# The weighted values of a group of query tiles: three parts over three turns, or all in one

## The chip, the cores and the metric

The kernel runs on the 8 cores of one Trainium2 chip, every core with the same program and its own data. The metric is the time of one execution in microseconds (us) on the device, that of the slowest core. Several executions are timed; one further execution is recorded by the hardware profiler, and all rows below come from its slowest core.

## The reference

One transformer layer on `x` of shape (4, 1024, 128): causal attention with 16 heads of 64, a residual layer norm, a mixture of 16 experts (the best 2 per token) with a shared expert, and a second residual layer norm. What the change touches is inside the attention:

```python
q = einsum('bse,hde->bhsd', x, Wq) + bq          # k and v alike
scores = einsum('bhsd,bhtd->bhst', q, k) / 8     # future positions masked
att = softmax(scores, axis=-1) / 8
z = einsum('bhst,bhtd->bhsd', att, v)            # the "weighted values"
z = z.reshape(b, s, h * dh)
return z @ proj
```

The reshape doesn't bring the heads back beside the positions: 512 rows of the output depend on 8 heads alone. So a core can take one batch entry and half of the heads and finish its 512 tokens by itself.

## The kernel before

**Tiling.** A core has 8 heads, as 4 pairs (`NPAIR`), and 1024 positions, as 8 query tiles of 128 (`QT`). A *step* `g` is one query tile of one pair (32 steps), a *turn* is one head of one step (64 turns, two to a step). Query tile `qt` of a pair sees `qt + 1` key tiles, so a score row is 128 wide in the first two turns of a pair and 1024 in the last two.

**One turn.** The five engines run their own instruction lists, and semaphores alone tie them together. For turn `t`, in the order of each list:

- TensorE: `scores(t)` (line 504, and 508 for the causal mask) into `ps_s`; `transposes(t - 4)` (line 522) of the finished probabilities into `ps_t`; then the weighted values that fall due; then one piece of shared work, if the turn has one: a projection of queries, keys or values (line 442), an output projection (line 552) and others.
- VectorE: `maxima(t)` (line 812), its share of the evacuation of `ps_t` to `pt` (line 690), the reciprocal of the row sums of the turn before (line 817), halves of projections.
- ScalarE: its share of the evacuation (line 688), `exponentials(t)` (line 712) into a ring of probabilities, first halves of projections, and `take_z` (line 725), which moves a finished group from `ps_z` to `zt`.
- GpSimd: scales the probabilities (line 338), and later splits expert weights.
- SyncE: issues DMAs. Once the four groups of a pair are in `zt`, four of them bring `zt` to `zs` for the output projection.

`ps_s` has one area for each of the two heads, so `scores(t)` waits for the exponentials of turn `t - 2`, which read the same area. `ps_t` has two banks in turn, so a transposition into one waits for the copy out of it.

**Weighted values.** Two steps (four turns) are a *group* `gm`, 16 groups in all, four to a pair (`m` = 0 to 3). With `m` the group has `2m + 2` key tiles, and for each key tile two matmuls (one a head), 64 columns of `v` against up to 256 query columns. The profile records each of these matmuls as two, so a group is 8, 16, 24 or 32 records for `m` = 0 to 3. `V_AT` says in which turns they are issued, and the loop in `weighted_values` cuts the key tiles into `V_PARTS` parts; the first part holds the waits (all copies of the group into `pt`, and `ps_z` free), and the last one signals `pv_done`, for which `take_z` waits in the same turn's place on ScalarE:

```python
for _gm in range(GROUPS - 1):
    for _part in range(V_PARTS):
        V_AT.setdefault(min(4 * _gm + V_LAG + _part, TURNS + 1), []).append((_gm, _part))
...
for kt in range(part * (2 * m + 2) // V_PARTS, (part + 1) * (2 * m + 2) // V_PARTS):
```

The three parts of a group thus lie in turns `4 gm + 8`, `+ 9` and `+ 10`; for `m` = 0 the first of them is empty. The largest group of a pair (`m` = 3) falls on turns 4 to 6 of the next pair, where score rows are 384 and 512 wide and transpositions are one or two a turn. The last group (15) is issued after the last turn, all parts in a row.

**The end of attention.** Turns 64 to 67 hold no scores. They hold the last transpositions and evacuations, group 14 (turns 64 and 65), the transposition of the router's weights (line 573) and the first three `gate_up` (line 442) with their `silu` on ScalarE (line 742) and `gated` on VectorE (line 910). `transposes(61)` to `(63)` come in turns 65 to 67. After them follow group 15 and the expert layers.

Of the kernel before, what the change touches and what calls it, by code (L numbers as in the profile page):

```python
# [49 lines left out]
DIRECT = QT // 2  # L50
T_LAG = 4
V_LAG = 8
V_PARTS = 3
LAST_TURN = TURNS + T_LAG
WGU_STEPS = [STEPS - QT + k for k in (-1, 0, 0, 1, 2, 3, 4, 5, 6)]
V_TURNS = [0, 1, 2, 3, 4, 5, 5, 6]
# [10 lines left out]
# [3 lines that stand above are left out]
# [37 lines left out]
def at_least(engine, semaphore, value):  # L107

    if value > 0:
        engine.wait_ge(semaphore, value)  # L110
# [8 lines left out]
def layer(nc, d, out):  # L119
    with ExitStack() as ctx:  # L120
# [151 lines left out]
        with nc.Block() as block:  # L272
# [165 lines left out]
            def _(pe):  # L438
# [87 lines left out]
                def weighted_values(gm, part):  # L526

                    n, m = divmod(gm, MT)
                    if part == 0:
                        copied = T_OF[n * QT + 2 * m + 1, 1][-1] // 2 + 1  # L530
                        pe.wait_ge(evac_act, copied)
                        pe.wait_ge(evac_dve, copied)
                        if n == 0:
                            pe.wait_ge(m_freed, M_OF["v", QT - 1] + 1)
                        at_least(pe, z_done, gm)
                    for kt in range(part * (2 * m + 2) // V_PARTS, (part + 1) * (2 * m + 2) // V_PARTS):
                        i0 = max(kt - 2 * m, 0)
                        for h in range(2):
                            cols = slice(n * P + h * DH, n * P + (h + 1) * DH)
                            last = nc.tensor.matmul(ps_z[h * DH:(h + 1) * DH, i0 * P:2 * P],  # L540
                                                    v[:, kt, cols],
                                                    pt[:, h, gm % 2, kt, i0:2, :].rearrange("p i q -> p (i q)"),
                                                    start=kt == 0, stop=kt == 2 * m + 1)
                    if part == V_PARTS - 1:
                        last.then_inc(pv_done, 1)
# [40 lines left out]
                def gate_up(q):  # L586
                    c, k = FFN[q]
                    if q == 0:

                        pe.wait_ge(exp_done, 2 * STEPS)  # L590
                        pe.wait_ge(wgu_split, NT)
                    if k == 0:
                        pe.wait_ge(m_freed, M_OF["xT", c * TT + TT - 1] + 1)
                    at_least(pe, su_done, q + 1 - FFN_RING)
                    tokens = slice(c * CHUNK, (c + 1) * CHUNK)
                    for which, bank in enumerate(ffn_banks(q)):
                        last = three_products(bank, [wgu[:, i, which, HIDDEN[k], :] for i in range(2)],
                                              [xn[:, i, tokens] for i in range(2)])
                    last.then_inc(gu_done, 1)
# [34 lines left out]
                for turn in range(LAST_TURN):  # L634
# [8 lines left out]
                    if turn in FFN_TURNS:  # L643
                        gate_up(FFN_TURNS.index(turn))
                for part in range(V_PARTS):
                    weighted_values(GROUPS - 1, part)
# [46 lines left out]
            def _(act):  # L693
# [22 lines left out]
                def take_z(gm):  # L716

                    n, m = divmod(gm, MT)
                    act.wait_ge(pv_done, gm + 1)
                    if m == 0:  # L720
                        at_least(act, z_moved, n * 64)
                    rows = 2 * P // H
                    dst = zt[:, :].rearrange("p (o q i) -> p o q i", o=2, q=HP)[:, :, :, m * rows:(m + 1) * rows]
                    src = ps_z[:, 0:2 * P].rearrange("p (i q o) -> p o q i", q=HP, o=2)
                    nc.scalar.copy(dst, src).then_inc(z_done, 1)
# [32 lines left out]
                for turn in range(LAST_TURN):  # L758
# [13 lines left out]
                    for gm, part in V_AT.get(turn, ()):  # L772
                        if part == V_PARTS - 1:
                            take_z(gm)
# [285 lines left out]
```

## Time and profile before

| | |
|---|---|
| timed executions | 200.7, 201.41, 201.87 us (median 201.41) |
| profiled execution, span of the slowest core | 200.2 us (all cores: 197.2 to 200.2) |
| TensorE matmul busy | 184.0 us, 92% of the span |
| VectorE / ScalarE / GpSimd busy | 118.9 / 106.0 / 81.0 us |
| mean granted TensorE clock of the slowest core | 0.986 |

The profiled execution's own time is given as its span, from the first to the last instruction of its slowest core; the median of the timed executions is 1.2 us above it. Engines overlap, so their busy times don't add up to the span. The records of matmuls overlap too (each ends when its result is out, and the next starts before that), so the distance from one start to the next is what a matmul costs.

### The profile page before, as it was taken

The numbers are of one execution on the slowest core, as the hardware profiler recorded it, in microseconds if no ns is written. First come the engines' busy times: TensorE is split into PE (matmuls) and PEld (weight loads), VectorE is DVE, ScalarE is ACT, GpSimd is POOL, SyncE is SP. The second block draws the span as 40 slices with busy tenths as digits, with TensorE's granted clock in tenths as the row PEclk, the third lists the DMA queues.
The fourth block names the chain that finished last, engine by engine and source line by source line (L and its number), as shares of the span: only waits on it lengthen the run. The fifth ranks groups of instructions, "written<-read, shape, count | busy, mean of one in ns | idle before, by whom it ended". The sixth has DMA issues, their size and how long they took to land.

```text
span 200.2 us, 4499 instructions; the slowest of 8 cores (197.2 to 200.2 us)
## 1 busy us (share of the span) xinstructions
PE 184.0 (92%) x1228; PEld 132.8 (66%) x1228; DVE 118.9 (59%) x316; ACT 106.0 (53%) x242; POOL 81.0 (40%) x120
## 2 busy tenths in 40 slices
PE   6399999999999999999999999989989999977790
PEld 2175667676756867675786766658657778978580
DVE  0438877855547568563756957476871436426663
ACT  0543467777646766775667666455786322063200
POOL 4483424345353442513255286986782000100032
PEclk9999999999999999999999999999999999996997
DMA  4879970861926940291693039160000032000010
GB/s 118 231 245 202 224 225 10 177 141 35 224 60 106 216 101 3 50 226 43 116 221 89 0 65 227 25 108 3 2 0 0 3 58 51 2 0 0 0 29 26
DMA packets 18583, 18.32 MB, mean 92 GB/s; under 512 B 9984, under 2 KB 11904, under 8 KB 18560
## 3 DMA queue, kind: packets, MB, share of 16 engines
q1 hardware_dynamic: 18272, 17.77, 39.0%
q10 hardware_dynamic: 288, 0.27, 0.4%
q8 instruction: 11, 0.18, 0.4%
q14 instruction: 12, 0.10, 0.2%
HBM read 4.14 MB, written 0.26 MB: 22 GB/s over the span
## 4 chain that ended last, share of the span: by engine, by line
PE 85%; issue 4%; DVE 3%; ACT 3%; DMA 2%; POOL 0%; SPq 0%; POOLq 0%; DVEq 0%; ACTq 0%
PE ps_s L504 19%; PE ps_z L540 19%; PE ps_t L522 16%; PE ps_s L442 9%; PE ps_m L442 6%; PE ps_t L626 4%; PE ps_m L552 4%; PE ps_s L508 2%; DMA raw<-xT 2%; PE ps_z L442 1%; PE ps_s L458 1%; PE ps_s L609 1%; PE ps_t L458 1%; PE ps_z L609 1%; ACT bv L742 1%
## 5 line engine op out<-in xcount | busy, mean ns | idle before, releaser
L338 POOL TENSOR_SCALAR probs<-probs,rinv 128x128 f32<-128x128 f32 (+7 forms) x64 | 47.7, 746 | 66.5 <-DVE rinv L817 66.5
L812 DVE TENSOR_REDUCE negmax<-ps_s 128x1 f32<-128x128 f32 (+7 forms) x64 | 48.4, 755 | 33.2 <-PE ps_s L508 32.8
L712 ACT ACTIVATE probs<-ps_s,negmax 128x128 f32<-128x128 f32 (+7 forms) x64 | 47.6, 743 | 24.2 <-DVE negmax L812 23.4
L504 PE MATMUL ps_s<-k,q 128*128 128x512 f32 (+3 forms) x176 | 45.4, 369 | 0.9 <-ACT probs L712 0.7
L522 PE MATMUL ps_t<-ident,probs 128*128 128x128 f32 x288 | 42.8, 275 | 0.8 <-ACT pt L688 0.6
L540 PE MATMUL ps_z<-pt,v 128*64 128x256 f32 (+1 forms) x320 | 40.2, 371 | 0.6 <-DVE pt L690 0.4
L504 PEld LDWEIGHTS ps_s<-k,q 128*128 128x128 f32 x176 | 28.5, 189 | 14.2 <-issue 11.4
L688 ACT COPY pt<-ps_t 128x512 f32<-128x512 f32 (+3 forms) x48 | 25.5, 531 | 22.8 <-PE ps_t L522 22.6
L522 PEld LDWEIGHTS ps_t<-ident,probs 128*128 128x128 f32 x288 | 30.8, 141 | 2.0 <-issue 1.5
L690 DVE COPY pt<-ps_t 128x128 f32<-128x128 f32 (+3 forms) x48 | 23.3, 485 | 8.4 <-PE ps_t L522 8.3
L540 PEld LDWEIGHTS ps_z<-pt,v 128*64 128x64 f32 x320 | 19.9, 136 | 12.4 <-issue 6.8
L442 PE MATMUL ps_s<-xn,split 128*128 128x256 f32 x108 | 17.3, 310 | 2.3 <-DVE probs L910 2.3
L409 POOL TENSOR_TENSOR veps<-mv,epst 128x1 f32<-128x1 f32 x8 | 1.5, 190 | 42.0 <-DVE mv L829 21.1
L442 PEld LDWEIGHTS ps_s<-xn,split 128*128 128x128 f32 x108 | 15.0, 208 | 3.5 <-issue 2.8
L442 PE MATMUL ps_m<-split 128*128 128x512 f32 x48 | 15.2, 424 | 0.0
L508 PE MATMUL ps_s<-maskb,identb 128*128 128x128 bf16 x64 | 14.7, 230 | 0.0
L508 PEld LDWEIGHTS ps_s<-maskb,identb 128*128 128x128 bf16 x64 | 6.1, 95 | 10.5 <-issue 9.1
L712 ACT ACTIVATION_READ_ACCUMULATOR probs<-ps_s,negmax 128x1 f32 x64 | 12.5, 195 | 0.0
L817 DVE RECIPROCAL rinv<-rowsum 128x1 f32<-128x1 f32 x64 | 9.8, 153 | 0.0
L742 ACT ACTIVATE bv<-ps_s 128x256 f32<-128x256 f32 x12 | 4.6, 384 | 8.8 <-PE ps_s L442 8.3
L442 PEld LDWEIGHTS ps_m<-split 128*128 128x128 f32 x48 | 7.9, 190 | 1.8 <-issue 1.2
L910 DVE TENSOR_TENSOR raw<-bv,ps_s 128x256 f32<-128x256 f32 x6 | 2.5, 421 | 9.6 <-ACT bv L742 9.6
(116 smaller groups left out, 187.9 us busy)
## 6 DMA issues: line engine op xcount, KB each, us to landing
q<-qk SPq DMA_DIRECT2D x28, 256.0 KB, 3.8
k<-qk SPq DMA_DIRECT2D x32, 128.0 KB, 3.6
zs<-zt SPq DMA_DIRECT2D x16, 128.0 KB, 3.0
raw<-w_gate_up SPq DMA_DIRECT2D x2, 512.0 KB, 5.6
pw<-proj SPq DMA_DIRECT2D x1, 512.0 KB, 8.4
wd<-w_down SPq DMA_DIRECT2D x1, 512.0 KB, 7.9
raw<-w_qk SPq DMA_DIRECT2D x1, 384.0 KB, 7.4
raw<-xT ACTq DMA_DIRECT2D x1, 256.0 KB, 2.8
```

What stands on the lines that cost most here:

```text
L338: nc.gpsimd.tensor_scalar(row, row, rinv[:, h, g % RING:g % RING + 1], SCALE, ALU.mult, ALU.mult).then_inc(probs_done, 1)
L442: last = nc.tensor.matmul(bank, a[x], b[y], start=i == 0, stop=i == 2 and not open_end)
L504: nc.tensor.matmul(score_cols(g, h)[:, c0:c1], q2[n % 2][:, h, i, tile], k2[n % 2][:, h, c0:c1], start=i == 0, stop=i == 1 and c1 < w)
L508: nc.tensor.matmul(score_cols(g, h)[:, w - P:w], identb[:, :], maskb[:, :], start=False, stop=True).then_inc(scores_done, 1)
L522: last = nc.tensor.transpose(ps_t[:, u % 2, (kt - k0) * P:(kt - k0 + 1) * P], probs[:, h, g % RING, kt * P:(kt + 1) * P], ident[:, :])
L540: last = nc.tensor.matmul(ps_z[h * DH:(h + 1) * DH, i0 * P:2 * P], v[:, kt, cols], pt[:, h, gm % 2, kt, i0:2, :].rearrange("p i q -> p (i ...
L552: last = nc.tensor.matmul(ps_m[:, 0:E], zs[:, q].rearrange("p h r -> p (h r)"), pw[:, q, :], start=q == 0, stop=q == HP - 1)
L688: nc.scalar.copy(dst, src).then_inc(evac_act, 1)
L690: nc.vector.tensor_copy(dst, src).then_inc(evac_dve, 1)
L712: nc.scalar.activation(probs[:, h, g % RING, 0:w], score_cols(g, h), ACT.Exp, bias=negmax[:, h, g % RING:g % RING + 1], accum_out=rowsum[: ...
L812: nc.vector.tensor_reduce(negmax[:, h, g % RING:g % RING + 1], score_cols(g, h), AX.X, ALU.max, negate=True).then_inc(max_done, 1)
L817: nc.vector.reciprocal(rinv[:, h, g % RING:g % RING + 1], rowsum[:, h, g % RING:g % RING + 1]).then_inc(rinv_done, 1)
```

## The change

```diff
 T_LAG = 4
 V_LAG = 8
-V_PARTS = 3
+V_PARTS = 1
 LAST_TURN = TURNS + T_LAG
```

A group has one part, in turn `4 gm + 8`, which takes all of its key tiles. No matmul is added or removed. The waits of the first part stay where they were; `pv_done` comes at the end of the one part, and `take_z(gm)` on ScalarE moves up by two turns to turn `4 gm + 8`. For group 14 it moves from turn 65 to 64. VectorE's and GpSimd's lists are the same as before.

What TensorE issues around the largest group of a pair, turns 20 to 22 of the second pair (`ps_s` scores and mask, `ps_t` transpositions, `ps_z` weighted values; here a weighted value is one row for its two records). Before:

```order
L540 MATMUL ps_z<-pt,v 64x256 x4
L504 MATMUL ps_s<-k,q 128x384 x2
L508 MATMUL ps_s<-maskb,identb 128x128
L522 MATMUL ps_t<-ident,probs 128x128
L540 MATMUL ps_z<-pt,v 64x256 x6
L504 MATMUL ps_s<-k,q 128x512 x2
L508 MATMUL ps_s<-maskb,identb 128x128
L522 MATMUL ps_t<-ident,probs 128x128 x2
L540 MATMUL ps_z<-pt,v 64x256 x4
L540 MATMUL ps_z<-pt,v 64x128 x2
L504 MATMUL ps_s<-k,q 128x512 x2
L508 MATMUL ps_s<-maskb,identb 128x128
```

And the same place on TensorE in the changed kernel, up to the projection of turn 23:

```order
L540 MATMUL ps_z<-pt,v 64x256 x14
L540 MATMUL ps_z<-pt,v 64x128 x2
L504 MATMUL ps_s<-k,q 128x384 x2
L508 MATMUL ps_s<-maskb,identb 128x128
L522 MATMUL ps_t<-ident,probs 128x128
L504 MATMUL ps_s<-k,q 128x512 x2
L508 MATMUL ps_s<-maskb,identb 128x128
L522 MATMUL ps_t<-ident,probs 128x128 x2
L504 MATMUL ps_s<-k,q 128x512 x2
L508 MATMUL ps_s<-maskb,identb 128x128
L522 MATMUL ps_t<-ident,probs 128x128 x2
L442 MATMUL ps_m<-split 128x512 x3
```

All sixteen matmuls stand ahead of the scores of turn 21, and between the scores of turns 21, 22 and 23 only one and two transpositions are left.

TensorE in turns 64 to 66, at the end of attention (`ps_m` the router's weights, `ps_s` from `xn` the `gate_up`). Before:

```order
L522 MATMUL ps_t<-ident,probs 128x128 x7
L540 MATMUL ps_z<-pt,v 64x256 x4
L573 MATMUL ps_m<-ident,cc 32x128 x2
L442 MATMUL ps_s<-xn,split 128x256 x6
L522 MATMUL ps_t<-ident,probs 128x128 x7
L540 MATMUL ps_z<-pt,v 64x256 x6
L540 MATMUL ps_z<-pt,v 64x128 x2
L522 MATMUL ps_t<-ident,probs 128x128 x8
```

The changed kernel at this place on TensorE:

```order
L522 MATMUL ps_t<-ident,probs 128x128 x7
L540 MATMUL ps_z<-pt,v 64x256 x10
L540 MATMUL ps_z<-pt,v 64x128 x2
L573 MATMUL ps_m<-ident,cc 32x128 x2
L442 MATMUL ps_s<-xn,split 128x256 x6
L522 MATMUL ps_t<-ident,probs 128x128 x15
L442 MATMUL ps_s<-xn,split 128x256 x6
L522 MATMUL ps_t<-ident,probs 128x128 x8
```

The eight matmuls of turn 65 moved ahead of the router's weights and the first `gate_up`, and the transpositions of turns 65 and 66 (7 and 8, printed as 15) now follow each other.

## Rows read from the trace of the kernel before

**Rows 1.** Timeline, TensorE alone, turns 20 to 36: start, us, instructions, operands, count.

```profile
54.47 1.08 PE L540 MATMUL ps_z<-pt,v 128*64 128x256 f32 x8
55.48 0.62 PE L504 MATMUL ps_s<-k,q 128*128 128x384 f32 x2
55.94 0.23 PE L508 MATMUL ps_s<-maskb,identb 128*128 128x128 bf16 x1
56.01 0.28 PE L522 MATMUL ps_t<-ident,probs 128*128 128x128 f32 x1
56.22 1.52 PE L540 MATMUL ps_z<-pt,v 128*64 128x256 f32 x12
57.67 0.73 PE L504 MATMUL ps_s<-k,q 128*128 128x512 f32 x2
...
58.63 1.30 PE L540 MATMUL ps_z<-pt,v 128*64 128x256 f32 x12
59.86 0.73 PE L504 MATMUL ps_s<-k,q 128*128 128x512 f32 x2
...
60.50 0.39 PE L522 MATMUL ps_t<-ident,probs 128*128 128x128 f32 x2
60.64 0.95 PE L442 MATMUL ps_m<-split 128*128 128x512 f32 x3
61.43 0.79 PE L504 MATMUL ps_s<-k,q 128*128 128x512 f32 x4
...
63.35 0.23 PE L508 MATMUL ps_s<-maskb,identb 128*128 128x128 bf16 x1
...
66.21 0.97 PE L504 MATMUL ps_s<-k,q 128*128 128x512 f32 x4
...
69.24 1.05 PE L504 MATMUL ps_s<-k,q 128*128 128x512 f32 x4
...
79.48 0.33 PE L504 MATMUL ps_s<-k,q 128*128 128x128 f32 x2
...
88.47 0.52 PE L504 MATMUL ps_s<-k,q 128*128 128x384 f32 x2
```

**Rows 2.** Timeline, all engines, turns 55 to 57; in brackets: idle before, and releaser.

```profile
129.65 0.23 PE L508 MATMUL ps_s<-maskb,identb 128*128 128x128 bf16 x1
...
129.98 0.69 DVE L812 TENSOR_REDUCE negmax<-ps_s 128x1 f32<-128x512 f32 x1 [1.34 <-PE ps_s L508]
...
130.82 0.69 ACT L712 ACTIVATE probs<-ps_s,negmax 128x512 f32<-128x512 f32 x1 [1.15 <-DVE negmax L812]
...
131.85 0.47 PE L504 MATMUL ps_s<-k,q 128*128 128x512 f32 x1 [0.71 <-ACT probs L712]
```

**Rows 3.** Groups by form, 384 wide: busy us, mean ns | idle before, releaser.

```profile
L812 DVE TENSOR_REDUCE negmax<-ps_s 128x1 f32<-128x384 f32 x8 | 4.5, 558 | 2.2 <-PE ps_s L508 2.2
...
L712 ACT ACTIVATE probs<-ps_s,negmax 128x384 f32<-128x384 f32 x8 | 4.6, 581 | 5.6 <-DVE negmax L812 5.6
```

**Rows 4.** Timeline, TensorE alone: group 15, issued in a row.

```profile
157.95 3.46 PE L540 MATMUL ps_z<-pt,v 128*64 128x256 f32 x32 [0.41 <-DVE pt L690]
```

**Rows 5.** Timeline, all engines, turns 64 to 66.

```profile
149.06 1.08 PE L540 MATMUL ps_z<-pt,v 128*64 128x256 f32 x8
...
150.37 0.38 PE L573 MATMUL ps_m<-ident,cc 128*32 128x128 f32 x2 [0.23 <-DVE xn L839]
150.71 0.95 PE L442 MATMUL ps_s<-xn,split 128*128 128x256 f32 x6
...
151.75 1.28 ACT L742 ACT_TABLE_LOAD   x1 [0.54 <-PE ps_s L442]
152.36 1.74 PE L540 MATMUL ps_z<-pt,v 128*64 128x256 f32 x16
...
153.32 0.58 ACT L688 COPY pt<-ps_t 128x512 f32<-128x512 f32 x1
...
154.05 1.14 PE L522 MATMUL ps_t<-ident,probs 128*128 128x128 f32 x8
```

## The prediction

> **What bounds the kernel now.** I read the page first (busy times, then the chain that ended last), then TensorE's waits, then the timeline. TensorE is busy 92% of the span of 200.2 us, and the chain is made of its instructions almost throughout. So what counts is the start-to-start distance on TensorE, and the question is where TensorE waits or loses time today and where it would after the change.
>
> Two things are to be seen there. First, a part of weighted values costs more than its records. Eight records take 1.01 us (54.47 to 55.48) and twelve take 1.45 (56.22 to 57.67), so one costs 0.11 and a part has 0.15 on top; records 128 wide count half. Going from one transposition into a part also takes 0.21 (56.01 to 56.22), where two transpositions followed by a projection take 0.14 in all (60.50 to 60.64), so a transposition alone is 0.11 and leads on with 0.03. All from [rows 1]. A part taken out of a turn thus saves about 0.15 + 0.17 = 0.32 us, wherever TensorE is what holds the turn.
>
> Second, TensorE isn't always what holds it. Scores of turn t wait for the exponentials of turn t-2, and this round trip has a floor that no matmul shortens. In turns 55 to 57 it stands bare: from the mask at 129.65 over the maximum (0.69) and the exponentials (0.69) to the next scores at 131.85 are 2.20 us, of which TensorE waits 0.71 [rows 2]. So the floor is 0.82 us plus the two durations. At 384 wide it is 0.82 + 0.56 + 0.58 = 1.96 [rows 3]. From 384 to 512 the maximum grows by 0.13 and the exponentials by 0.11 [rows 2, 3], so I estimate 2.44 at 640. Elsewhere TensorE's two turns are longer than that, partly because parts of weighted values lie between the scores.
>
> **The change, stretch by stretch.** It moves matmuls and removes none. I take the second pair and cut it where the largest groups end.
>
> *Turns 20 to 24, group of 32 records.* The merged part: 28 records at 0.11, 4 at 0.055, 0.15 on top, 3.45 us; group 15, which runs in a row today, has 3.46 [rows 4]. Starting at 54.47, scores 21 start at 57.92. Their block up to the transposition is 0.53 (55.48 to 56.01), one transposition and the passage 0.03, so scores 22 start at 58.48. Their block is 0.64 (59.86 to 60.50), two transpositions 0.14: TensorE is ready at 59.26. But the mask of turn 21 starts at 57.92 + 0.46 = 58.38, and the floor lets scores 23 start at 60.34: a wait of 1.08. Then 0.64, 0.14 and the projection's 0.79 (60.64 to 61.43): scores 24 at 61.91. The floor from turn 22 (mask at 59.05, plus 2.20) is 61.25 and doesn't bind. Before: 61.43 [rows 1]. So the stretch **loses 0.5**. The two parts that it sheds save 0.6, and the wait costs 1.08. There are three such groups, at turns 20, 36 and 52. The third has no projection in its fourth turn, so there the floor binds twice; I take 0.5 for it too: **+1.5**. Bounds for each: +0.2, if a wait that ends while the array is still busy costs less than in the bare case, and +0.7.
>
> *Turns 24 to 28, group of 8.* Its matmuls move from turns 25 and 26 into turn 24, as one part of 4 at 0.11, 4 at 0.055 and 0.15, 0.81 us. The mask of turn 25 starts 1.92 after scores 24 today (61.43 to 63.35). With the part it is about 2.64: I take 0.72 of the 0.81, since the floor from turn 23 (mask at 60.43, plus 2.20) holds scores 25 to 62.63 today, and the part covers that little wait. Then the floor at 640 holds scores 27 to 2.64 + 2.44 = 5.08 after scores 24, where today they come at 4.78 (66.21). The rest, 3.03 to 69.24, holds the output projection and stays [rows 1]. **+0.3** for turns 24 and 40. At turn 56 the group lies where the 0.71 of [rows 2] is waited today, and covers it: 0.3 - 0.7 = -0.4. In the first pair, turn 8, the value projections have been issued just before and I take -0.15, half of one part's saving. Sum **0.0**; bounds -0.9 and +0.8.
>
> *Turns 28 to 32 and 32 to 36, groups of 16 and 24.* Each sheds two parts, 0.64, out of 10.24 and 8.99 us (69.24 to 79.48 to 88.47) [rows 1]. Score rows are 896 and 1024 wide in turns 28 to 31, and the estimate of the floor at 1024, 0.82 + 1.22 + 1.13 = 3.2 us by the same growth, is about as long as two turns of scores, transpositions and a projection. In turns 33 to 36 seven and eight transpositions a turn wait for the copy out of their bank. So most of the saving is given back: I take -0.2 for each of the first kind and -0.1 for each of the second, between -0.64 (nothing given back) and +0.1. Four and three of them: **-1.1**; bounds -4.5 and +0.7.
>
> *The end, turns 64 to 67.* This is where a cover is taken away. Today eight records of group 14 are followed by the router's weights at 150.37, for which TensorE waits 0.23, and by the first gate_up at 150.71. Its silu needs a table load, which ScalarE starts only when that gate_up is done (idle 0.54, released by it): 1.28 us, then silu, then at 153.32 the copy out of the bank into which transposes(62) are written, at 154.05. The other sixteen records, 152.36 to 154.05, run exactly under this table load [rows 5]. After the change they stand ahead of the router's weights. The merged part is 20 at 0.11, 4 at 0.055 and 0.15, 2.57 us: router's weights at 151.63 instead of 150.37, no wait; the gate_up, the load, the copy and transposes(62) 1.26 later, and between transposes(61) and (62) nothing is left to issue. All that follows hangs on transposes(62). **+1.25.** If the load could start ahead of its wait, some 1.0 of it would go: bound +0.25.
>
> *At nothing:* take_z moves up two turns on ScalarE. It waits for the part, and behind it stand the next turn's copy and exponentials, whose scores come after the same part anyway. The four DMAs from zt to zs on SyncE's queue start earlier, with nothing new ahead of them. VectorE's and GpSimd's queues keep their order; they stand idle during a burst and have to be quick after it, which is the floor above. If that cover goes, a late take_z adds its own 0.36 a group in the turns held by the floor.
>
> Sum: 1.5 + 0.0 - 1.1 + 1.25 = **+1.6 us**: the profiled execution's span from 200.2 to 201.8. The median of the runs shown lies 1.2 above that span, so 201.4 becomes **203.0**.
>
> The Trainium skill bears on the first of the two readings. "TensorEngine Tiling (Array Packing)", section Key Properties, says that a change of the tiling mode drains the TensorE, and weighted values use 64 columns of the array between instructions that use 128. The rows agree that each passage costs something (0.21 against 0.03, and 0.15 behind). By that rule alone, 25 parts fewer, the change would gain about 8 us; by the rows the round trip takes most of it back.
>
> **The rivals.** *Faster.* The saved passages are kept in the wide turns: if VectorE and ScalarE keep up in turns 28 to 36 and their like, the seven stretches give 7 x 0.64 = 4.5 instead of 1.1, and the time is 203.0 - 3.4 = 199.6. It decides at a mean gain of 0.39 a stretch, where the sum is nought. For it: the widths there are those at which TensorE waits least today. Against: with the parts gone, the estimated floor of 3.2 us is met, and projections wait for halves that VectorE takes behind its reciprocals.
>
> *No change that can be told.* Half a per cent, 1 us, is about what a measurement of this kernel can tell. The end costs less, since the table load turns out to start earlier (+0.25), and the rest stays: 202.0. Or the waits after a burst are those of the lower bound: 1.6 - 0.9 = +0.7, 202.1. Against: the load's row names its releaser [rows 5].
>
> *Slower still.* VectorE and ScalarE come out of a burst with copies, halves and take_z in front of maxima, so each wait is longer than the floor. At 0.4 for each of seven small-row stretches it adds 2.8: 205.8. For it: in-order lists. Against: a burst of 3.45 us gives them time to clear them.
>
> **How the numbers follow.** The forecast 0.52, faster 0.10, no change 0.30, slower still 0.08. The range 201.0 to 204.2 takes in the no-change case and the middle of the bounds, and leaves out most of the faster and the slower-still case, about 2 in 10. For the forecast alone it is 202.4 to 204.2. Faster by over 0.5% 0.10, within 0.30, slower by over 0.5% 0.52 + 0.08 = 0.60.
>
> **What would show it.** In the profile after: scores 23, 39 and 55 waiting about 1 us for exponentials; one part of 32 records of about 3.45 us at turn 20; scores 24 to 28 and 20 to 24 longer, 28 to 36 a little shorter; transposes(62) waiting more than 1 us for a copy, behind the table load; TensorE's listed waits for ScalarE several times what they are. I'm wrong if the wide stretches show their full 0.64, or if the gap ahead of transposes(62) stays under 0.3.

## The result, and the profile after

| | before | after |
|---|---|---|
| timed executions, median | 201.81 us | 203.78 us |
| ratio of undisturbed runs, 95% interval | 1 | 1.0102 (1.0077 to 1.0127) |
| profiled execution, slowest core (all cores) | 200.2 us (197.2 to 200.2) | 202.3 us (198.2 to 202.3) |
| TensorE matmul busy, slowest core | 184.0 us, 92% | 177.8 us, 88% |

The ratio leaves out the few executions in which some cores ran at a lower granted clock (one of the kernel before took 224.5 us, with 0.80 to 0.83 on four cores). The change makes the kernel slower by 1.0%, some 2.05 us; the forecast was +1.6. TensorE's busy time falls by 6.2 us, and the span still grows: the saved passages are there, and waits take more than their place.

To find the place, I cut each profiled execution at the first score matmul of every fourth turn and took the median of each stretch over the 8 cores. The differences, in us:

| stretches (group in them) | before | after | difference | forecast |
|---|---|---|---|---|
| 20-24, 36-40, 52-56 (32 records) | 7.68, 7.59, 7.09 | 7.93, 7.88, 7.79 | +0.25, +0.29, +0.70 | 3 x +0.5 |
| 8-12, 24-28, 40-44, 56-60 (8) | 7.59, 7.82, 7.82, 8.61 | 7.41, 8.00, 8.36, 8.09 | -0.18, +0.18, +0.54, -0.52 | -0.15, +0.3, +0.3, -0.4 |
| 12-16, 28-32, 44-48, 60-63 (16) | 9.46, 10.22, 10.22, 7.07 | 9.38, 9.95, 9.95, 7.02 | -0.08, -0.27, -0.27, -0.05 | 4 x -0.2 |
| 16-20, 32-36, 48-52 (24) | 8.76, 9.00, 8.66 | 8.70, 9.38, 9.05 | -0.06, **+0.38, +0.39** | 3 x -0.1 |
| scores 63 to group 15 | 12.41 | 13.42 | +1.01 | +1.25 |

They add up to +2.3. What follows group 15 is the same code in both and isn't in the sum. It varies from core to core for another reason (last section), by more than many of these differences; so the stretches are the finer instrument, and the ratio says whether a kernel is faster.

TensorE alone after the change, turns 20 to 27, answering to [rows 1]; columns are start, us, instruction, operands, count, and in brackets the idle time before with its releaser:

```profile
54.00 3.46 PE L540 MATMUL ps_z<-pt,v 128*64 128x256 f32 x32
57.39 0.62 PE L504 MATMUL ps_s<-k,q 128*128 128x384 f32 x2
57.85 0.23 PE L508 MATMUL ps_s<-maskb,identb 128*128 128x128 bf16 x1
...
59.71 0.70 PE L504 MATMUL ps_s<-k,q 128*128 128x512 f32 x2 [0.75 <-ACT probs L712]
...
61.24 0.79 PE L504 MATMUL ps_s<-k,q 128*128 128x512 f32 x4
...
66.25 0.93 PE L504 MATMUL ps_s<-k,q 128*128 128x512 f32 x4 [0.56 <-ACT probs L712]
```

One part of 3.39 us (54.00 to 57.39), and scores 23 stand and wait for exponentials(21), 1.86 us after the mask of turn 21 (57.85 to 59.71). Scores 27, at 66.25, wait again. The two engines in between, turn 21:

```profile
58.18 0.56 DVE L812 TENSOR_REDUCE negmax<-ps_s 128x1 f32<-128x384 f32 x1 [2.90 <-PE ps_s L508]
...
58.89 0.58 ACT L712 ACTIVATE probs<-ps_s,negmax 128x384 f32<-128x384 f32 x1 [0.97 <-DVE negmax L812]
```

VectorE had idled 2.90 us through the merged part and then starts 0.33 after the mask: it is not late, there was nothing for it to do. In the list of TensorE's waits this shows as eight waits where there was one of 0.7 [rows 2]:

```profile
PE ps_s L504 <- ACT probs L712: 5.1, 8, 0.9
PE ps_t L522 <- ACT pt L688: 2.4, 3, 1.6
```

(in total, times, longest). The end of attention, all engines, answering to [rows 5]:

```profile
150.19 2.60 PE L540 MATMUL ps_z<-pt,v 128*64 128x256 f32 x24
...
152.72 0.39 PE L573 MATMUL ps_m<-ident,cc 128*32 128x128 f32 x2
...
152.87 0.96 PE L442 MATMUL ps_s<-xn,split 128*128 128x256 f32 x6
...
153.67 0.93 PE L522 MATMUL ps_t<-ident,probs 128*128 128x128 f32 x7
153.91 1.28 ACT L742 ACT_TABLE_LOAD   x1
155.20 0.38 ACT L742 ACTIVATE bv<-ps_s 128x256 f32<-128x256 f32 x1
155.49 0.58 ACT L688 COPY pt<-ps_t 128x512 f32<-128x512 f32 x1
...
156.21 1.15 PE L522 MATMUL ps_t<-ident,probs 128*128 128x128 f32 x8 [1.61 <-ACT pt L688]
```

The table load still starts 1.04 after the gate_up (152.87 to 153.91, as 150.71 to 151.75), but nothing lies under it any more: transposes(62) wait 1.61 us.

### The profile page after: what moved, and what is told of

Its sections match the earlier page's. It is cut to its first block, busy times and chain, and to the rows that moved or that the text cites. A ratio compares the mean times of both kernels' runs of the same rounds, so it can differ in the third digit from the quotient of the medians.

```text
span 202.3 us, 4499 instructions; the slowest of 8 cores (198.2 to 202.3 us)
## 1 busy us (share of the span) xinstructions
PE 177.8 (88%) x1228; PEld 134.7 (67%) x1228; DVE 118.7 (59%) x316; ACT 104.7 (52%) x242; POOL 81.0 (40%) x120
## 4 chain that ended last, share of the span: by engine, by line
PE 63%; DVE 9%; issue 9%; ACT 7%; DMA 6%; SPq 4%; POOL 0%; ACTq 0%; POOLq 0%; DVEq 0%
PE ps_z L540 17%; PE ps_s L504 14%; PE ps_t L522 11%; PE ps_s L442 7%; DVE negmax L812 5%; PE ps_t L626 4%; DMA k<-qk 4%; PE ps_m L552 4%; ACT probs L712 3%; PE ps_m L442 3%; SPq L298 2%; DMA raw<-w_qk 2%; SPq L296 2%; PE ps_s L508 1%; ACT pt L688 1%
## 5 line engine op out<-in xcount | busy, mean ns | idle before, releaser
L504 PE MATMUL ps_s<-k,q 128*128 128x512 f32 (+3 forms) x176 | 44.7, 366 | 7.1 <-ACT probs L712 5.1
L522 PE MATMUL ps_t<-ident,probs 128*128 128x128 f32 x288 | 43.4, 275 | 4.0 <-ACT pt L688 2.4
L540 PE MATMUL ps_z<-pt,v 128*64 128x256 f32 (+1 forms) x320 | 34.7, 363 | 0.5 <-DVE pt L690 0.4
L540 PEld LDWEIGHTS ps_z<-pt,v 128*64 128x64 f32 x320 | 22.8, 137 | 11.2 <-issue 2.9
L725 ACT COPY zt<-ps_z 128x256 f32<-128x256 f32 x16 | 5.9, 368 | 12.7 <-PE ps_z L540 12.7
```

The costliest lines, as they stand in the source:

```text
L504: nc.tensor.matmul(score_cols(g, h)[:, c0:c1], q2[n % 2][:, h, i, tile], k2[n % 2][:, h, c0:c1], start=i == 0, stop=i == 1 and c1 < w)
L522: last = nc.tensor.transpose(ps_t[:, u % 2, (kt - k0) * P:(kt - k0 + 1) * P], probs[:, h, g % RING, kt * P:(kt + 1) * P], ident[:, :])
```

## The experiments

The first account (A in the expectations) is that of the prediction: in narrow turns the round trip from mask to next scores holds TensorE once the parts between the scores are gone, and at the end the table load loses its cover. Its rivals are told with each run. In the diffs, `PARTS` gives each group its own number of parts and stands wherever `V_PARTS` stood.

**The end alone.** Only group 14 is issued as one part.

```diff
-V_PARTS = 3
+PARTS = [1 if gm == GROUPS - 2 else 3 for gm in range(GROUPS)]
```

> Group 14 alone in one part (turn 64), all others in three as before. Theory A (the sixteen records moved ahead of the router's weights no longer cover the ScalarE table load, and transposes(62) wait for the copy behind it): turns up to 63 as before to 0.05 us, the stretch from scores 63 to the first record of group 15 about 1.0 us longer, the time 0.5% up. Rival B (the end costs nothing by itself, and its 1.0 us in the changed kernel is lateness carried over from earlier bursts): that stretch within 0.2 us of before, time the same.

Measured: ratio 1.0064 (1.0014 to 1.0114). All stretches up to scores 63 are as before to 0.01; from scores 63 to group 15 it takes 13.44 against 12.41. The wait is the one of the changed kernel:

```profile
PE ps_t L522 <- ACT pt L688: 2.2, 2, 1.6
```

So A holds here: the end costs 1.03 us by itself.

**All but the end.** The complement: group 14 keeps its three parts.

```diff
+PARTS = [3 if gm == GROUPS - 2 else 1 for gm in range(GROUPS)]
```

> All groups in one part except group 14, which keeps three. Theory A: the stretch from scores 63 to group 15 as in the kernel before to 0.1 us, turns 8 to 63 as in the changed kernel (1.35 us longer than before), the time about 1.3 us over before (0.6%). Rival B: the stretch after scores 63 stays about 1.0 us longer than before, the time as in the changed kernel (1.0%).

Measured: 1.0009 (0.9967 to 1.0051), which leaves the sign open. The stretches don't: up to scores 63 they are those of the changed kernel to 0.02 (118.90 from scores 8 to 63, against 118.88, and 117.60 before), and from there to group 15 the time of before (12.39). The two halves of the change add up. The ratio, which goes by the slowest core, doesn't show the +1.3; over all cores of the runs behind the ratio the median span is 199.3 us against 198.3 for before, so most of it is there. The slowest core stood 1.0 us above the median core of its run here and 1.6 in before, on the mean. That this is luck at the end (last section) is likely, but of the timed runs there are only spans and clocks, so it isn't shown.

**The table load moved.** The changed kernel, with a tiny silu on ScalarE ahead of turn 64's work, so that the table comes under the merged part.

```diff
+warm = sb("warm", [P, 1])
...
+                    if turn == TURNS:
+                        nc.scalar.activation(warm[:, :], rowsum[:, 0, 0:1], ACT.Silu)
```

> All groups in one part, and one small silu on a [128,1] column added on ScalarE at the start of turn 64's shared work, so that the table is loaded while TensorE runs group 14. Theory A: the wait of transposes(62) falls from 1.6 us to under 0.5, the stretch after scores 63 falls by 0.9 to 1.2 us, the time about 0.5% under the changed kernel. Rival C (transposes(62) wait for the copies of transposes(61) whatever ScalarE does before): the wait stays over 1 us, the time as in the changed kernel.

Measured: 1.0008 (0.9981 to 1.0035). From scores 63 to group 15: 12.28, 1.14 less than in the changed kernel, and no transposition waits longer than 0.6 for such a copy, transposes(62) included:

```profile
PE ps_t L523 <- ACT pt L689: 1.4, 3, 0.6
```

The wait at the end was the table load. The same two lines in the kernel before:

> The kernel before with the same early silu. Theory A: the load is covered by sixteen records today, so the stretch after scores 63 gains at most 0.3 us, and the time is the same as before. Rival C: no difference either; a gain of 0.8 us or more would say that the load isn't covered in the kernel before, against A.

Measured: 0.9963 (0.9932 to 0.9994), and in the stretch only 12.35 against 12.41. The load was covered before, as [rows 5] have it. The total says more than the 0.06 that the stretch shows; with the tail's spread I don't read the rest.

**The round trip shortened.** Maxima and exponentials work on the first 128 columns alone, whatever the row's width (the softmax of the other columns is left out, and their probabilities stay zero). TensorE's work is the same. First in the kernel before, then in the changed one.

```diff
-nc.vector.tensor_reduce(negmax[:, h, g % RING:g % RING + 1], score_cols(g, h), AX.X, ALU.max,
+nc.vector.tensor_reduce(negmax[:, h, g % RING:g % RING + 1], score_cols(g, h)[:, 0:P], AX.X, ALU.max,
...
-nc.scalar.activation(probs[:, h, g % RING, 0:w], score_cols(g, h), ACT.Exp,
+nc.scalar.activation(probs[:, h, g % RING, 0:P], score_cols(g, h)[:, 0:P], ACT.Exp,
...
+nc.vector.memset(probs[:, :, :, :], 0.0)
```

> The kernel before with a short softmax: maximum and exponentials over the first 128 columns of a score row alone (the rest of the probabilities stays at zero, so this part of the computation is left out), and one memset of the ring at the start. TensorE's list is unchanged. It is the partner of the next run. The floor of the round trip is then 0.82 + 0.28 + 0.38 = 1.5 us at every width. Theory A (parts cost 0.3 us each on TensorE, and this holds the turns): turns 8 to 63 shorten by less than 2 us, since TensorE already holds nearly all turns; the 0.7 us wait of scores 57 goes. Rival D (ScalarE and VectorE hold most turns): they shorten by more than 5 us.

Measured: 0.9897 (0.9870 to 0.9923). From scores 8 to 63 it is 115.08 against 117.60: 2.5 less, where A allowed 2 and its rival wanted 5. TensorE was nearly, but not quite, the only bound before.

> The same short softmax in the changed kernel (all groups in one part); the same part of the computation is left out. Theory A (the saved passages are given back to the round trip of the softmax): with the floor at 1.5 us the saving is kept, turns 8 to 63 are 3 to 7 us SHORTER than in the partner, and the waits of scores for exponentials fall from 5.1 us to under 1.5. Rival E (a burst costs time by itself, or lists of VectorE and ScalarE are late whatever the softmax takes): turns 8 to 63 stay 1 us or more LONGER than in the partner, as they are with the full softmax (1.3).

Measured: 0.9739 (0.9719 to 0.9760). From scores 8 to 63 it is 110.90, **4.2 us less than its partner in three parts**, where with full rows one part is 1.3 more (118.88 against 117.60). So the sign of the change from scores 8 to 63 hangs on what the softmax takes on VectorE and ScalarE. Against the partner, stretch by stretch, each group of 32 now gains 0.22, 0.20 and 0.09 where with full rows it lost 0.25, 0.29 and 0.70: that shows A in the narrow turns. Most of the 4.2 comes from elsewhere, though: each group of 16 gains 0.67 to 0.72, 2.8 in all, which is the whole 0.64 that the prediction gave for two parts, and of which it took most to be given back. In those wide turns the short rows also empty VectorE's list (its busy time falls from 118.9 to 97.6 us between the two kernels in three parts), so there this run can't tell the round trip from a full list. The groups of 24 stay 0.12 to 0.18 longer even so. Nor is the wait gone altogether:

```profile
PE ps_s L504 <- ACT probs L712: 1.5, 4, 0.7
```

The end, which has no scores, keeps its price here too (13.37 against 12.36).

**Only where it pays.** One part for six of the groups whose own stretch had become shorter (0, 1, 5, 9, 12, 13), three for the rest.

```diff
+PARTS = [1 if gm in (0, 1, 5, 9, 12, 13) else 3 for gm in range(GROUPS)]
```

> One part for groups 0, 1, 5, 9, 12 and 13 (those whose stretch got shorter in the changed kernel), three for all others. Theory A: turns 28 to 32 and 44 to 48 each 0.3 us shorter than before, turns 56 to 60 by 0.4 to 0.7, turns 8 to 16 by 0.2, nothing longer by more than 0.1 (turns 20 to 24 and 52 to 56 as before): 1.2 to 1.5 us in all, the time 0.4 to 0.7% under the kernel before. Rival F (these gains only make up for the lateness of the stretch before them): less than 0.4 us in all, the time the same.

Measured: 1.0172 (1.0134 to 1.0210), slower than either kernel. A's expectation failed, in two ways. Turns 28 to 32 and 44 to 48 do gain 0.27 and 0.28, but turns 32 to 36 and 48 to 52, whose groups are untouched, lose 0.55 and 0.56. The rival F had such gains only make up for lateness brought in from the stretch before, and the time the same. It is the other way round, and the time isn't the same: the gain comes first and is paid for a stretch later, by what VectorE does late (below). And turns 56 to 60 lose 3.0, by a wait that neither kernel has. All engines, turns 54 to 59:

```profile
128.64 0.36 ACT L725 COPY zt<-ps_z 128x256 f32<-128x256 f32 x1
...
129.13 2.64 SPq L320 DMA_DIRECT2D zs<-zt  x4
...
135.75 0.37 ACT L725 COPY zt<-ps_z 128x256 f32<-128x256 f32 x1 [3.53 <-DMA zs<-zt]
136.02 0.80 ACT L712 ACTIVATE probs<-ps_s,negmax 128x640 f32<-128x640 f32 x1
...
137.05 1.62 PE L504 MATMUL ps_s<-k,q 128*128 128x512 f32 x4 [3.15 <-ACT probs L712]
```

take_z(12) overwrites `zt`, which four DMAs still read. With group 11 in three parts and group 12 in one, it follows take_z(11) by two turns instead of four, stands 3.53 us in ScalarE's list, and exponentials(57) behind it hold scores 59. In the changed kernel both groups move, and take_z(11) and (12) are 6.1 us apart (128.28 and 134.41), enough for the DMAs.

**Two parts.** `V_PARTS = 2`: half the passages saved, bursts half as long.

> Two parts for every group, in turns 4gm+8 and 4gm+9. Theory A: about half of the parts' cost is saved and two turns in four still hold a part, so no wait of scores for exponentials passes 0.6 us; turns 8 to 63 between 1.5 us shorter and 0.3 longer than before, the end 0.2 to 0.6 us longer; the time within 0.5% of before. Rival E (a burst costs by itself, in step with its length): half of the changed kernel's loss, turns 8 to 63 0.6 us longer.

Measured: 1.0065 (1.0046 to 1.0085). From scores 8 to 63 it is 119.24, +1.64: both expectations missed. Two parts are no better than one there (118.88), with waits of another pattern:

```profile
PE ps_s L504 <- ACT probs L712: 2.2, 5, 1.0
...
PE ps_t L522 <- ACT pt L688: 1.3, 2, 0.9
```

By stretches, turns 32 to 36 and 48 to 52 lose 0.38 each, as in the changed kernel, and the weighted values come 1.77 behind scores 32 (79.36 to 81.13), as far as they do in the changed kernel (below). Turns 52 to 56 lose 0.88, while turns 28 to 32 and 44 to 48 don't gain but lose 0.10 each. I have no breakdown of that by part; it only shows that the time doesn't run evenly with the number of parts.

**The group of 24 alone** (2, 6, 10), and **the group of 32 alone** (3, 7, 11), each in one part with all other groups in three, to find whether turns 32 to 36 lose by their own group.

```diff
+PARTS = [1 if gm in (2, 6, 10) else 3 for gm in range(GROUPS)]
```

> One part for groups 2, 6 and 10 alone (24 records, at turns 16, 32 and 48), three parts for all others. Theory G (the 0.4 us that stretches 32 to 36 and 48 to 52 lose in the changed kernel is lateness carried over from the stretch before, where group 16 records shed its parts): those stretches are 0.1 to 0.6 us SHORTER than before here, all else within 0.1. Rival H (their loss is their own, from seven and eight transpositions a turn without a part between): 0.3 us or more LONGER, as in the changed kernel.

Measured: 0.9980 (0.9954 to 1.0006). Turns 16-20, 32-36 and 48-52 take 0.06, 0.17 and 0.17 **less**; no other stretch moves by more than 0.04. By itself the group of 24 gains, as the prediction had it, so the +0.38 is brought in from the stretch before, whose merged group alone brought a loss in the run above: G is shown, H (its own loss) falls. The rows, scores 32 and then the part of 24 behind the transpositions:

```profile
79.18 0.33 PE L504 MATMUL ps_s<-k,q 128*128 128x128 f32 x2
...
80.41 2.60 PE L540 MATMUL ps_z<-pt,v 128*64 128x256 f32 x24
```

The part follows scores 32 by 1.23 us. After the change the same two are 1.78 apart (79.19 and 80.97, below).

```diff
+PARTS = [1 if gm in (3, 7, 11) else 3 for gm in range(GROUPS)]
```

> One part for groups 3, 7 and 11 alone (32 records, at turns 20, 36 and 52), three for all others. Theory A (after the burst the round trip holds the light turns): scores 23, 39 and 55 wait 0.7 to 0.8 us, stretches 20 to 24 and 36 to 40 are 0.25 us longer, 52 to 56 by 0.7, the rest within 0.2 of before; the time 0.3 to 0.7% up. Rival I (scores 23 and 39 are late because of the small groups and the ones before): those three stretches within 0.1 of before.

Measured: 1.0048 (1.0019 to 1.0077). Turns 20-24, 36-40 and 52-56: +0.29, +0.39 and +0.71, near the changed kernel's +0.25, +0.29 and +0.70. Turns 56-60 get 0.42 back, with group 12 still in three parts: scores 56 come later, and scores 57 behind them wait 0.30 where they waited 0.71. Four waits where before had one:

```profile
PE ps_s L504 <- ACT probs L712: 2.6, 4, 0.8
```

**A filler in the round trip.** The changed kernel with the early silu, and the projection of turn 19 (and 35) moved to turn 21 (37), where TensorE stands.

```diff
-QK_TURNS = [[7, 9, 11, 15]] + [[3, 7, 13, 15]] * (NPAIR - 2)
+QK_TURNS = [[7, 9, 11, 15]] + [[5, 7, 13, 15]] * (NPAIR - 2)
```

> The changed kernel with the early silu, and in the second and third pair the first projection for the next pair moved from the fourth to the sixth turn (turn 21 and 37), into the light turns behind the largest group. Theory A: the projection's 0.78 us lie under the wait of scores 23 and 39 (0.75 each), so each of the two pairs gains about 0.7, and the end about 1.1: the time 1.0 to 1.3% under the changed kernel, within 0.4% of the kernel before. Rival: the projection's own results come later and something waits for them, no gain beyond the silu's.

Measured: 1.0110 (1.0086 to 1.0135), a miss. Turns 16 to 20 lose the projection and shorten by 0.78, turns 20 to 24 lengthen by 1.49 against the changed kernel. TensorE, turns 20 to 23:

```profile
53.19 3.46 PE L541 MATMUL ps_z<-pt,v 128*64 128x256 f32 x32 [0.66 <-ACT pt L689]
...
57.14 0.95 PE L443 MATMUL ps_m<-split 128*128 128x512 f32 x3
...
60.33 0.93 PE L443 MATMUL ps_m<-split 128*128 128x512 f32 x3 [0.44 <-DVE qk L799]
```

The wait of scores 23 is down to 0.06, as A had it. But where the projection was taken from it had covered something too: the part of 32 now waits 0.66 for the last copy into `pt`. Where it was put, its half stands in VectorE's list, and the next projection waits 0.44 for it. Work moved into a wait was itself a cover.

**One part of one group, into the one wait of before.** The kernel before with the early silu, and of all parts only the first of group 12 that isn't empty moved, from turn 57 to 56, ahead of the wait of 0.71 in [rows 2]; take_z(12) stays in turn 58.

```diff
-V_AT.setdefault(min(4 * _gm + V_LAG + _part, TURNS + 1), []).append((_gm, _part))
+V_AT.setdefault(min(4 * _gm + V_LAG + (0 if (_gm, _part) == (12, 1) else _part), TURNS + 1), []).append((_gm, _part))
```

> The kernel before with the early silu, and the first half of group 12 (turn 57) one turn earlier, in turn 56, where scores 57 wait 0.7 us for exponentials; its second half stays in turn 58, so take_z stays too. Theory A: the half's 0.58 us lie under that wait, and turn 57 is 0.6 shorter: turns 56 to 60 0.3 to 0.6 us shorter, the rest as before, the time 0.2 to 0.5% under the kernel before. Rival: the wait reappears at scores 58, no change.

Measured: 0.9972 (0.9949 to 0.9995). Turns 56 to 60 shorten by 0.55, all other stretches up to scores 63 are unchanged, and scores 57 no longer wait. TensorE:

```profile
129.24 0.88 PE L505 MATMUL ps_s<-k,q 128*128 128x512 f32 x4
...
130.64 0.65 PE L541 MATMUL ps_z<-pt,v 128*64 128x256 f32 x4
131.24 0.89 PE L505 MATMUL ps_s<-k,q 128*128 128x512 f32 x4
```

Scores 57 still come 2.00 us after scores 56, with the part in between for nothing. It beats both kernels, by 0.3% under before. The early silu alone came out at 0.9963, which the time can't tell from it; by the stretches the moved part is worth the 0.55.

## Why the prediction came out as it did

**Right: which engine waits, and where.** Scores 23 wait 0.75 for exponentials(21), the part of 32 takes 3.39 us (I had 3.45), the round trip at 384 is 1.86 (1.96), and a short softmax turns the change's sign (4.2 us gained from scores 8 to 63 instead of 1.3 lost). The Trainium skill's "TensorEngine Tiling (Array Packing)", section Key Properties, says that a change of tiling mode drains TensorE. By that rule alone the prediction's estimate was a gain of about 8 us; the traces show about half of it with the short softmax (the 4.2), and none with the full one.

**The group of 32: right in kind, too dear twice.** +0.25 and +0.29 against 0.5, near the lower bound. Scores 23 came 2.32 after scores 21 (57.39 to 59.71) where I had 2.42. (The listed wait is 0.75 where I had 1.08, but it counts from the end of the last record, and records overlap.) The part took 0.06 less than my sum. That sum put 0.15 on top of a part, where [rows 1] give 0.13 (1.01 less eight times 0.11), and held it against the 3.46 of [rows 4], which is a busy time and not a distance of starts. The third cost +0.70, at my upper bound. As I had said, the round trip binds twice there, as no projection covers the second time; but I took 0.5 for it all the same. Scores 55 come 0.31 later after scores 52 than before (6.62 for 6.31), and scores 56 another 0.38 (1.17 for 0.79). The sum was +1.24 for 1.5.

**The group of 8: right in sum, in part by luck.** About 0.0 as forecast; three of its four terms are within 0.12 and came out below, turn 40 cost 0.24 more than I took, and the errors cancel. The -0.52 at turn 56 isn't quite what I said either. That the small group can cover the wait of scores 57 is shown (the last experiment gains 0.55 so), but 0.42 of it came back with the group of 32 alone, which makes scores 56 late. So the +0.70 and the -0.52 belong together.

**The group of 16: right in its own stretch,** -0.67 in sum for -0.8, with -0.27 in the second and third pair and -0.05 to -0.08 in the others, where I had -0.2 for each.

**The end: right.** +1.01 for 1.25. The router's weights came 2.53 after the start of the part (1.31 before), +1.22 where I had 1.26; the gate_up then came 0.15 behind them, where before it took 0.34 (150.37 to 150.71), which gives 0.19 back. That is all of the difference: from the table load to transposes(62) it is 2.30 in both.

**Wrong: "Turns 28 to 32 and 32 to 36", the term of -0.1 for each group of 24.** It was +0.38 and +0.39 in the second and third pair, -0.06 in the first, a sum of +0.7 for -0.3. I costed each stretch as if it began with all engines where they were before. It doesn't, and turns 28 to 36, which I had a little shorter, are 0.11 longer. After the change, VectorE and TensorE, turns 30 to 32:

```profile
75.67 0.23 PE L508 MATMUL ps_s<-maskb,identb 128*128 128x128 bf16 x1
...
76.00 1.22 DVE L812 TENSOR_REDUCE negmax<-ps_s 128x1 f32<-128x1024 f32 x1 [0.86 <-PE ps_s L508]
...
77.33 0.23 PE L508 MATMUL ps_s<-maskb,identb 128*128 128x128 bf16 x1
...
77.55 0.73 DVE L796 SCALAR_TENSOR_TENSOR qk<-ps_m,bqs,qk 128x512 fp32r<-128x512 f32 x1
...
78.19 0.72 DVE L833 TENSOR_SCALAR x<-x1pre,mv,rstd 128x128 f32<-128x128 f32 x1
...
78.83 1.21 DVE L812 TENSOR_REDUCE negmax<-ps_s 128x1 f32<-128x1024 f32 x1
...
79.19 0.33 PE L504 MATMUL ps_s<-k,q 128*128 128x128 f32 x2
...
79.97 0.41 DVE L690 COPY pt<-ps_t 128x256 f32<-128x256 f32 x1
...
80.52 0.52 PE L522 MATMUL ps_t<-ident,probs 128*128 128x128 f32 x3 [0.49 <-DVE pt L690]
80.97 2.60 PE L540 MATMUL ps_z<-pt,v 128*64 128x256 f32 x24
```

The same instructions in the kernel before:

```profile
75.39 0.23 PE L508 MATMUL ps_s<-maskb,identb 128*128 128x128 bf16 x1
...
75.73 1.22 DVE L812 TENSOR_REDUCE negmax<-ps_s 128x1 f32<-128x1024 f32 x1 [1.67 <-PE ps_s L508]
...
78.05 0.23 PE L508 MATMUL ps_s<-maskb,identb 128*128 128x128 bf16 x1
...
78.56 1.21 DVE L812 TENSOR_REDUCE negmax<-ps_s 128x1 f32<-128x1024 f32 x1
...
79.69 0.41 DVE L690 COPY pt<-ps_t 128x256 f32<-128x256 f32 x1
...
80.70 1.08 PE L540 MATMUL ps_z<-pt,v 128*64 128x256 f32 x8
```

Scores 28 start at 69.24 in both profiles, so the times of the two can be compared. With all of group 5 in turn 28, the mask of turn 30 comes 0.28 later (75.67 for 75.39). From there VectorE works without a gap up to the copy of `ps_t` (maximum, copy, reciprocal, half, norm, maximum, copy), so the copy comes 0.28 later as well (79.97 for 79.69). TensorE meanwhile sheds its parts in turns 29 and 30 and reaches scores 32 0.29 *earlier*. What it gained there it waits for at the transpositions behind (0.49), and the 0.28 on top. From scores 32 to the weighted values behind them it is 1.78 (79.19 to 80.97), where it was 1.22 before (79.48 in [rows 1] to 80.70) and 1.23 with the group of 24 alone: +0.55, less the 0.17 which the part of 24 gains by itself, is the +0.38 measured. And +0.55 without it is what turns 32 to 36 lost where only the group of 16 was moved. The group of 16 therefore costs 0.28 over eight turns in these pairs, though it looks like a gain of 0.27 over its own four. Which group brings the loss is shown by the two runs; that it comes by VectorE's list is read from these rows.

**"At nothing", take_z and its DMAs: held here, but not by the reason given.** I wrote that the DMAs start earlier with nothing new ahead of them. What counts is the next take_z behind them: at a distance of two turns it cost 3.0 us.

The forecast of 203.0 was 0.8 below the median of 203.78. Half of that is the base, as before has a median of 201.81 over more executions, where I had 201.41. The rest, 0.4, is what larger errors leave: by stretches the change cost 2.3, 0.7 more than I had. The group of 24 was 1.0 too low, and the other terms together came out 0.3 under what I took. The medians, which differ by 1.97, show 0.3 less than the stretches, which is within what the tail varies. So the nearness of the total is in part luck.

**Open.** Why two parts are as dear as one, and why the group of 8 cost 0.54 at turn 40 and 0.18 at turn 24, wasn't separated.

## What to carry to other kernels

Work that is grouped to save its own overhead leaves a hole where its pieces lay: before merging, ask of each piece which round trip or table load of the other engines runs under it, and check that the hole isn't longer than the saving. A gain at the end of a stretch counts only if the engine with the full list comes out of it earlier too; sum over two stretches, or read that engine's next deadline. And before moving an operation to an earlier place, check how far it then stands behind those that still read the buffer it writes.

## What the runs showed of the hardware

**TensorE's clock at the end.** From group 15 to the last matmul some cores took 36.15 us and some up to 37.66, in one execution of the kernel before. Before, core 4, two microseconds a row (stretch, us, then busy time with count of PE, PEld, DVE, ACT and POOL, granted clock, DMA share, GB/s):

```profile
178.00:180.00 2.00, 0.88 (x8) 0.68 (x6) 0.19 (x1) 1.97 (x3) 0.00 (x0) 1.00 0.00 0
180.00:182.00 2.00, 0.82 (x4) 0.86 (x5) 1.25 (x7) 1.04 (x4) 0.00 (x0) 0.75 0.00 0
182.00:184.00 2.00, 2.00 (x11) 2.00 (x11) 1.05 (x7) 0.38 (x1) 0.00 (x0) 0.50 0.00 0
```

From 178 to 182 TensorE was busy for 1.70 of 4.00 us; from 182 to 184, busy throughout, it was granted 0.50 of full speed, 1.2 GHz. The thin stretch alone doesn't decide it: core 1 was busy for 1.71 of the 4.00 us from 176 to 180, and its granted clock from 175 to 190 is 1.00. Which cores it hits differs from run to run (five of eight in this profile, four after the change), so the slowest core's time carries up to 1.5 us that have nothing to do with attention. In the profiles of the end alone and of the group of 32 alone the slowest core took 40.4 us for the same stretch, with 0.50 granted from 190 to 195, which is 4.2 us over the quickest.

**The table load.** It takes 1.28 us, and silu follows 0.01 behind it (153.91, 155.20); the tiny silu ahead of it, which only brings the table in, gave back 1.14 us in the changed kernel. The Trainium skill's "ScalarE: Activation LUTs", section What ACT_TABLE_LOAD costs, adds a drain of about 1.38 us to a load of about 1.28 us. Here the load agrees, and no drain shows on ScalarE on either side of it: the copy ahead of it ends at 153.84, 0.07 before the load starts at 153.91.
